# Context tokens first in the compression stage, routing transposes on VectorE, expert scaling on ScalarE

**Profile.** One profiled execution on the slowest core, in us unless ns is written; L12 is line 12 of the kernel. 1 busy time (PEld: TensorE's weight loads), 2 busy tenths in 40 slices (PEclk: granted clock), 3 DMA queues, 4 the chain that ended last, 5 costly groups with the idle time before them and its releaser, 6 DMA issues.

```text
span 6699.7 us, 119466 instructions
## 1 busy us (share of the span) xinstructions
PE 6490.4 (97%) x32812; PEld 5723.5 (85%) x32813; DVE 4641.7 (69%) x10991; ACT 2601.3 (39%) x4522; POOL 2129.9 (32%) x1999
## 2 busy tenths in 40 slices
PE   7989999999999899997999999999999999999998
PEld 6768888888888788886899999999999999999998
DVE  5657777777777644433777777777778777777776
ACT  3456666666666522221223232222223223332322
POOL 0010000100100023333455555555555555555554
PEclk9999999999999999998999999999999999999999
DMA  6442221222122243332555554555555555554553
GB/s 212 181 162 98 82 89 70 81 96 85 61 83 82 69 143 110 105 102 77 142 119 127 121 138 110 128 121 112 128 121 138 129 120 131 138 142 113 129 121 74
DMA packets 526343, 768.84 MB, mean 115 GB/s; under 512 B 217024, under 2 KB 352321, under 8 KB 526146
## 3 DMA queue, kind: packets, MB, share of 16 engines
q1 hardware_dynamic: 253218, 473.89, 20.7%
q0 software_dynamic: 110016, 292.17, 19.9%
q10 hardware_dynamic: 163040, 1.95, 1.6%
HBM read 527.10 MB, written 250.09 MB: 116 GB/s over the span
## 4 chain that ended last, share of the span: by engine, by line
PE 37%; DVE 8%; issue 4%; ACTq 2%; DVEq 2%; ACT 1%; DMA 0%; POOL 0%; SPq 0%; POOLq 0%
PE d_yps L60 4%; PE d_gate L61 4%; PE d_gate L60 4%; PE d_gate L62 4%; PE d_yps L62 4%; PE d_yps L61 4%; DVE d_h L1642 4%; PE d_up L61 4%; PE d_up L60 4%; PE d_up L62 4%; DVE d_w_lo L67 2%; DVEq L1400 1%; DVE d_xT_lo L67 1%; ACTq L1506 1%; ACTq L1400 1%
## 5 line engine op out<-in xcount | busy, mean ns | idle before, releaser
L1455 POOL DMA_INDIRECT d_x<-x1n,d_rows x1088 | 1168.5, 1074 | 357.6 <-issue 347.4
L1642 DVE STREAM_TRANSPOSE d_h<-d_inner 32x96 f32<-32x96 f32 x4352 | 1171.8, 269 | 54.5
L1465 POOL DMA_INDIRECT out_rows<-d_y,d_slots x272 | 460.1, 1692 | 1354.4 <-issue 981.1
L60 PE MATMUL d_gate<-d_w_hi,d_xT_hi 128*128 128x384 f32 x2176 | 739.3, 340 | 64.9 <-DVE d_xT_lo L67 64.4
L61 PE MATMUL d_gate<-d_w_lo,d_xT_hi 128*128 128x384 f32 x2176 | 737.6, 339 | 0.0
L61 PE MATMUL d_up<-d_w_lo,d_xT_hi 128*128 128x384 f32 x2176 | 736.1, 338 | 0.0
L62 PE MATMUL d_gate<-d_w_hi,d_xT_lo 128*128 128x384 f32 x2176 | 736.1, 338 | 0.0
L60 PE MATMUL d_up<-d_w_hi,d_xT_hi 128*128 128x384 f32 x2176 | 734.8, 338 | 0.0
L62 PE MATMUL d_up<-d_w_hi,d_xT_lo 128*128 128x384 f32 x2176 | 734.3, 337 | 0.0
L60 PE MATMUL d_yps<-d_w_hi,d_hT_hi 128*128 128x512 f32 x1632 | 647.6, 397 | 14.3 <-DVE d_hT_lo L67 13.2
L1514 ACT ACTIVATE d_xT_hi<-d_turned 128x512 fp32r<-128x512 f32 x544 | 313.8, 624 | 883.6 <-PE d_up L62 676.6
(11 more groups left out here) (238 smaller groups left out, 14834.6 us busy)
## 6 DMA issues: line engine op xcount, KB each, us to landing
d_raw<-in_L_ffn_gate_proj SPq DMA_DIRECT2D x64, 768.0 KB, 6.2
d_raw<-in_L_ffn_up_proj SPq DMA_DIRECT2D x64, 768.0 KB, 6.8
d_raw<-in_L_ffn_down_proj SPq DMA_DIRECT2D x64, 768.0 KB
outT<-b_out SPq DMA_DIRECT2D x129, 256.0 KB, 2.0
c_raw<-outT SPq DMA_DIRECT2D x124, 256.0 KB, 5.0
b_qc_hi<-qcT_hi SPq DMA_DIRECT2D x32, 768.0 KB, 4.3
b_qc_lo<-qcT_lo SPq DMA_DIRECT2D x32, 768.0 KB, 5.8
d_tokens<-table ACTq DMA_DIRECT2D x1088, 0.5 KB
```

The lines of the kernel that those rows point to most:

```text
L60: pe.matmul(out, lhsT_hi, rhs_hi, start=start, stop=False)
L1455: pool.indirect_dma_start(xg[i % 2][:, n, :], None, x1n.rearrange("t (a d) -> (t a) d", a=QUARTERS), bass.IndirectOffsetOnAxis(rows[i][:, ...
L1465: pool.indirect_dma_start(out, bass.IndirectOffsetOnAxis(slots[i][:, 0:1].bitcast(U32), 0), y[i % 2][:], None, compute_op=ALU.add).then_in ...
L1642: last = dve.transpose(h[j * BLOCK:(j + 1) * BLOCK, :, a * BLOCK:(a + 1) * BLOCK], inner[a * BLOCK:(a + 1) * BLOCK, :] .rearrange("p (c q) ...
```

**Old kernel.**

| what | before |
| --- | --- |
| median of 3 runs (lowest to highest) | 6701.85 us (6701.78 to 6704.06) |
| the profiled execution's own time | 6701.34 us |
| its span from first to last instruction | 6699.7 us |
| mean granted TensorE clock | 0.990 |
| TensorE (PE) busy | 6490.4 us, 97% |
| VectorE (DVE) busy | 4641.7 us, 69% |
| ScalarE (ACT) busy | 2601.3 us, 39% |
| GpSimd (POOL) busy | 2129.9 us, 32% |

**Computes.**

```python
def layer(x, ctx, itok, W):                       # x, ctx: 8 x 512 x 1024
    q, kv = _layernorm(x), ctx
    kv_c, q_c = kv @ W_kvc, q @ W_dq              # to 256 and 384 columns
    k_rope = _rope(kv_c @ W_kr)
    ...                                           # 16 heads; key k is seen where itok - 8 <= k <= itok
    x = x + attention_output @ W_o
    h = _layernorm(x).reshape(4096, 1024)
    p, sel = top_k(softmax(h @ gate_kernel), 8)   # 32 experts
    p = p / sum(p)
    # for each token and each chosen expert e, with weight p_e:
    #   y += p_e * ((silu(h @ gate_proj[e]) * (h @ up_proj[e])) @ down_proj[e])
    return x + y
```

**Change tried.** In `compress`, the context and x change places. The context is loaded, transposed and multiplied first, the weights are loaded and split in another order, the first product of each kind waits chunk by chunk for its transposed input, and the stores and the rotated key product move to other places in the trip. In `project_and_route`, all token tiles but the last are transposed by VectorE (16 block transposes from `xn` to `xnT`) and no longer by TensorE with a copy by ScalarE. In `run_experts`, ScalarE scales both halves of the result, and VectorE's transpose of gathered tokens and its computation of row numbers move from the head of a step to behind the turn of `h`, the transpose for the tile after the next one.

```diff
@@ -169,13 +171,14 @@
         def _(sp):
             def load_x(start):
                 for t in range(LT):
-                    sp.dma_start(raw[0][:, t:t + 1, :], tokens(x, start + t * P, 1)).then_inc(x_in[t], 16)
-
+                    sp.dma_start(raw[1][:, t:t + 1, :], tokens(x, start + t * P, 1)).then_inc(x_in[t], 16)
+
+            sp.dma_start(ident[:], ident_in).then_inc(ident_in_ok, 16)
+            sp.dma_start(raw[0][:], tokens(ctx_in, 0)).then_inc(ctx_loaded, 16)
+            sp.dma_start(wkvc_raw, W_kvc.rearrange("(c p) n -> p c n", p=P)).then_inc(w_in[0], 16)
+            load_x(0)
             for h in range(2):
-                sp.dma_start(wdq_raw[h], W_dq.rearrange("(h c p) n -> h p c n", p=P, h=2)[h]).then_inc(w_in[h], 16)
-            sp.dma_start(ident[:], ident_in).then_inc(ident_in_ok, 16)
-            load_x(0)
-            sp.dma_start(wkvc_raw, W_kvc.rearrange("(c p) n -> p c n", p=P)).then_inc(w_in[2], 16)
+                sp.dma_start(wdq_raw[h], W_dq.rearrange("(h c p) n -> h p c n", p=P, h=2)[h]).then_inc(w_in[1 + h], 16)
             for half in range(2):
                 sp.dma_start(wkr_raw[:, :, half * R:(half + 1) * R],
                              W_kr.rearrange("(c p) n -> p c n", p=P)).then_inc(w_in[3], 16)
@@ -183,32 +186,30 @@
             sp.dma_start(sin[:], sin_in).then_inc(consts_in, 16)
             for free in (qc_free, out_free):
                 sp.sem_inc(free, 1)
-            sp.wait_ge(w_lo, 3)
-            sp.dma_start(raw[1][:], tokens(ctx_in, 0)).then_inc(ctx_loaded, 16)
-            sp.wait_ge(tp_ok, DC)
-            load_x(L)
 
             def trip(b, ahead):
                 nxt = sp.snap(b * L + L) if ahead == 2 else b * L + L
+
+                def store(done, dram, parts, sem):
+                    sp.wait_ge(prod_done, b * NM + done + PB)
+                    for s in range(2):
+                        sp.dma_start(dram[s][b], parts[s][:].bitcast(F32)).then_inc(sem, 16)
+
+                if ahead:
+                    sp.wait_ge(tp_ok, b * NT + DC)
+                    sp.sem_inc(carry, 1)
+                    sp.dma_start(raw[0][:], tokens(ctx_in, nxt)).then_inc(ctx_loaded, 16)
+                store(X0, kvcT, kvc, stored)
                 if ahead:
                     sp.wait_ge(tp_ok, b * NT + NT)
                     sp.sem_inc(carry, 1)
-                    sp.dma_start(raw[1][:], tokens(ctx_in, nxt)).then_inc(ctx_loaded, 16)
-
-                for done, dram, parts, sem in ((QCC, qcT, qc, qc_stored), (QCC + KVCC, kvcT, kvc, stored), (NM, krT, kr, stored)):
-                    if done == NM and ahead == 2:
-                        later = sp.snap(b * L + 2 * L)
-                        sp.wait_ge(tp_ok, b * NT + NT + DC)
-                        sp.sem_inc(carry, 1)
-                        load_x(later)
-                    if done == NM:
-                        sp.wait_ge(qc_stored, b * 32 + 32)
-                        sp.sem_inc(qc_free, 1)
-                    sp.wait_ge(prod_done, b * NM + done + PB)
-                    for s in range(2):
-                        sp.dma_start(dram[s][b], parts[s][:].bitcast(F32)).then_inc(sem, 16)
+                    load_x(nxt)
+                store(KR + 1, krT, kr, stored)
                 sp.wait_ge(stored, b * 64 + 64)
                 sp.sem_inc(out_free, 1)
+                store(NM, qcT, qc, qc_stored)
+                sp.wait_ge(qc_stored, b * 32 + 32)
+                sp.sem_inc(qc_free, 1)
 
             trips(sp, trip)
...
@@ -254,43 +255,42 @@
                 act.activation(hi, whole, ACT.Copy).then_inc(w_hi, 1)
 
             split(0)
+            for n in range(DC):
+                evacuate(0, n)
             split(1)
-            deviation(0)
             split(2)
             split(3)
-            for n in range(DC):
-                evacuate(0, n)
+            deviation(0)
             act.wait_ge(ids_ok, 2)
 
             def trip(b, ahead):
                 def product(m, dst):
                     act.wait_ge(prod_ok, b * NM + m + 1)
-                    if m in (0, QCC):
-                        act.wait_ge(qc_free if m == 0 else out_free, b + 1)
+                    if m in (C0, X0):
+                        act.wait_ge(out_free if m == C0 else qc_free, b + 1)
                     act.activation(dst, prod[m % PB][:], ACT.Copy).then_inc(prod_hi, 1)
 
-                product(0, qc[0][:, 0, :])
-                for n in range(CTX_FIRST):
+                product(C0, kvc[0][:, 0, :])
+                for n in range(X_FIRST):
                     evacuate(b, DC + n)
                 distances(b)
-                product(1, qc[0][:, 1, :])
-                for n in range(CTX_FIRST, DC):
+                product(C0 + 1, kvc[0][:, 1, :])
+                for n in range(X_FIRST, DC):
                     evacuate(b, DC + n)
+                product(X0, qc[0][:, 0, :])
                 if ahead:
-                    deviation(b + 1)
-                product(2, qc[0][:, 2, :])
-                product(QCC, kvc[0][:, 0, :])
-                if ahead:
-                    for n in range(X_FIRST):
+                    for n in range(CTX_FIRST):
                         evacuate(b + 1, n)
-                product(QCC + 1, kvc[0][:, 1, :])
-                if ahead:
-                    for n in range(X_FIRST, DC):
-                        evacuate(b + 1, n)
-                act.wait_ge(prod_ok, b * NM + NM)
-                rope_swap(act, swapped, prod[(NM - 1) % PB]).then_inc(swap_ok, 1)
+                act.wait_ge(prod_ok, b * NM + KR + 1)
+                rope_swap(act, swapped, prod[KR % PB]).then_inc(swap_ok, 1)
                 act.wait_ge(turned_ok, b + 1)
                 act.activation(kr[0][:], turned[:], ACT.Copy).then_inc(prod_hi, 1)
+                product(X1, qc[0][:, 1, :])
+                if ahead:
+                    for n in range(CTX_FIRST, DC):
+                        evacuate(b + 1, n)
+                    deviation(b + 1)
+                product(X2, qc[0][:, 2, :])
 
             trips(act, trip)
 
...
@@ -300,9 +300,9 @@
 
             def transpose(b, n):
                 if n == 0:
+                    pe.wait_ge(ctx_loaded, b * 16 + 16)
+                if n == DC:
                     pe.wait_ge(xn_ok, b * LT + LT)
-                if n == DC:
-                    pe.wait_ge(ctx_loaded, b * 16 + 16)
                 pe.wait_ge(tp_done, b * NT + n + 1)
                 for t in range(LT):
                     mm = pe.transpose(tp[n % TPB][:, t * P:(t + 1) * P],
@@ -312,39 +312,40 @@
             for n in range(DC):
                 transpose(0, n)
             def trip(b, ahead):
-                def product(m, w, rhs, cols, chunks):
+                def product(m, w, rhs, cols, chunks, ready=None):
                     pe.wait_ge(prod_done, b * NM + m + 1)
                     for c in range(chunks):
+                        if ready is not None:
+                            pe.wait_ge(tp_done, b * NT + ready + c + 1 + TPB)
                         mm = split_product(pe, prod[m % PB][:], [w[s][:, c, cols] for s in range(2)],
                                            [rhs[s][:, c, :] for s in range(2)], c == 0, c == chunks - 1)
                     mm.then_inc(prod_ok, 1)
 
-                def compress_x(m):
-                    product(m, wdq, xT[0], slice(m * P, (m + 1) * P), DC)
+                def compress_x(m, place):
+                    product(place, wdq, xT[1], slice(m * P, (m + 1) * P), DC, DC if m == 0 else None)
 
                 def compress_ctx(m):
-                    product(QCC + m, wkvc, xT[1], slice(m * P, (m + 1) * P), DC)
-
+                    product(C0 + m, wkvc, xT[0], slice(m * P, (m + 1) * P), DC, 0 if m == 0 else None)
+
+                pe.wait_ge(w_lo, 1)
+                compress_ctx(0)
+                for n in range(X_FIRST):
+                    transpose(b, DC + n)
+                compress_ctx(1)
+                for n in range(X_FIRST, DC):
+                    transpose(b, DC + n)
                 pe.wait_ge(w_lo, len(pieces))
-                pe.wait_ge(tp_done, b * NT + DC + TPB)
-                compress_x(0)
-                for n in range(CTX_FIRST):
-                    transpose(b, DC + n)
-                compress_x(1)
-                for n in range(CTX_FIRST, DC):
-                    transpose(b, DC + n)
-                compress_x(2)
-                pe.wait_ge(tp_done, b * NT + NT + TPB)
-                compress_ctx(0)
+                compress_x(0, X0)
                 if ahead:
-                    for n in range(X_FIRST):
+                    for n in range(CTX_FIRST):
                         transpose(b + 1, n)
-                compress_ctx(1)
+                pe.wait_ge(prod_done, b * NM + X0 + PB)
+                product(KR, wkr, kvc, slice(0, P), KVCC)
+                compress_x(1, X1)
                 if ahead:
-                    for n in range(X_FIRST, DC):
```

(136 more changed lines are left out.)

**Outcome.** The kernel now needs 0.5% less time.

| | before | after |
| --- | --- | --- |
| median of 5 runs (lowest to highest) | 6702.98 us (6701.78 to 6704.06) | 6669.43 us (6666.45 to 6672.23) |
| ratio, 95% interval | | 0.995, 0.9936 to 0.9965 |
| span of the profiled execution | 6699.7 us | 6667.8 us |
| TensorE, VectorE, ScalarE busy | 6490.4, 4641.7, 2601.3 us | 6462.3, 4650.9, 2752.4 us |

The account below looks back on a forecast made before the run. TensorE, busy in 97% of the span, was taken to bound almost everything the change touches. From 6702 us, 12 us for the first stage and 28 us for routing came off, experts 0, giving 6662 us, range 6641 to 6685.

Parts of the forecast that it names:

- the middle term: Routing: 31 of 32 token turns leave TensorE for VectorE, a gain of 28 us.
- Routing, predicted 28 us: Routing: 31 turns leave TensorE at 0.9 us each; VectorE's 16 transposes, 7 us a tile, fit its idle time.
- First stage, predicted 12 us: First stage: context first saves 6 us net at the start and 6 us from later waits for normalised x.
- a new wait of 13 us: First stage, after the first product: x, normalised behind the context's evacuations and three weight splits, makes TensorE wait about 13 us.
- the later waits for x: First stage, after the start: 6 us gained from 8.6 us of waits, less a longer last store.
- the longer last store: End of the first stage: a cost deducted from the 8.6 us of later waits, leaving 6 us gained.
- Experts, predicted 0 us (give or take 12): Experts: TensorE's shorter waits for x are nearly offset by longer waits for h, so nothing is gained.
- One step held: Experts, around a change of expert: moving the 1.25 us transpose from ahead of the splits removes most of 22.8 us x waits.
- The step that failed: Experts: the transpose between the turn of h and its low part lengthens 13.2 us of waits by nearly what x saves.
- moving one scaling to ScalarE gives nothing: Experts, plain tile: TensorE never waits there, so moving one 0.75 us scaling to ScalarE gains nothing.
- The strongest way to a slower kernel: Experts: the moved transpose finds gathered tokens not landed, delaying h in 272 tiles; 0.2 us each costs 54 us, 6716 in all.
- a whole tile earlier: Experts: the moved transpose was said to come one whole tile sooner, so its gathered tokens might not have landed.

**Why the total was right and two of its parts were not.**

The prediction was 6662 us in a range of 6641 to 6685 us, as 12 us gained in the first stage, 28 us in routing and nothing in the experts. The kernel took 6669.4 us, against 6703.0 us before. Total and range held, but only the middle term was sized right. The first stage gained 15 us more than I gave it, and the experts lost 20 us that I took for nothing. That these two errors nearly cancel is luck: by the first alone the kernel would have taken some 6647 us, by the second alone some 6682 us, each near an end of the range.

**The main cause of the gain is work and waits taken off TensorE in two stages: 31 tile transposes in routing, and waits in the first stage.** With the first stage alone put back, the kernel took 6696.3 us, so that part is worth 26.9 us. With routing alone put back it took 6697.7 us, so that part is worth 28.2 us. With the experts alone put back it took 6649.7 us, so that part costs 19.7 us.

**Routing, predicted 28 us, measured 28.2 us.** The step was: 31 turns leave TensorE at about 0.9 us each, and VectorE can take them because it idles. TensorE was busy for 779.7 of the 780 us from 2350 to 3130 us of the kernel before, and VectorE for 320.5 us, so each turn was on the path. VectorE's 16 transposes took 7.18 us a tile, 0.45 us each, where 0.44 us was estimated from a shorter and a longer one. They leave VectorE idle still, here 5.63 us ahead of the residual:

```profile
2891.55 0.69 DVE L1216 TENSOR_TENSOR c_x<-c_x,c_acc 128x512 f32<-128x512 f32 x1 [5.63 <-PE c_acc L62]
...
2898.40 7.18 DVE L1244 STREAM_TRANSPOSE c_xnT<-c_xn 32x256 f32<-32x256 f32 x16 [0.35 <-issue]
```

The Trainium skill, page "VectorE: DVE Perf Modes", section "The three transpose paths", says that VectorE's transpose turns 32 x 32 blocks one by one and not a whole 128 x 128. The trace agrees: VectorE took 16 instructions for a tile of 128 x 1024, and 7.18 us. The Trainium skill, same page, section "Rules for kernel authors", sends a 128 x 128 transpose to TensorE where PSUM will do. Here the measurement decides otherwise. A tile cost TensorE some 0.9 us (28.2 us for 31), an eighth of VectorE's time, and yet with TensorE the limit and VectorE idle for more than half of the stage, the way that takes longer made the kernel 28.2 us faster.

**First stage, predicted 12 us, measured 26.9 us.** The steps were: the context fills the wait for x at the start, 6 us net, as a new wait of 13 us opens behind it; the later waits for x give another 6 us. The direction was right, the sizes were not. The one wait of 29.2 us less 13 us would leave 16 us, and what takes the other 10 us was not said. By 60 us the old kernel had started 55 matmuls and 64 transposes, the new one 100 and 76. At 0.232 and 0.115 us each, read from the spacing of starts, that is 11.8 us of work ahead. The new wait was 8.1 us and not 13, and two for the context came ahead of it, 10.7 and 4.7 us:

```profile
10.73 3.65 PE L308 MATMUL a_tp<-a_ident,a_ctx_raw 128*128 128x128 f32 x16 [10.73 <-DMA a_ctx_raw<-in_ctx]
19.12 3.66 PE L308 MATMUL a_tp<-a_ident,a_ctx_raw 128*128 128x128 f32 x16 [4.74 <-DVE a_ctxT_lo L67]
...
36.39 3.56 PE L308 MATMUL a_tp<-a_ident,a_x_raw 128*128 128x128 f32 x16 [8.14 <-DVE a_x_raw L383]
```

These three are 23.6 us. The old kernel waited 29.2, 1.8 and 3.4 us there, 34.4 us in all, so waits make 10.8 us of the head start. From 60 us to the stage's last product the old kernel then took 286.3 us and the new one 264.2 us, 10.3 us less beyond that head start. TensorE's waits in that stretch were 11.9 us before and 6.7 us after, which makes 5.2 us of it; what the other 5 us are is not shown. And the wait for the first queries of attention fell from 17.6 to 15.1 us: I had charged the longer last store as a cost, but it replaced the rotation of the key at the end, which is now done in mid trip. These three make 24.6 of the 26.9 us. How much of the start is the granted clock was not separated: between 35 and 40 us it is 0.76 before and 0.53 after, and between 45 and 50 us 0.79 before and 1.00 after.

**Experts, predicted 0 us (give or take 12), measured 19.7 us lost.** One step held: around a change of expert x is ready sooner, and TensorE's waits for it, without the first of the stage, fell from 22.8 to 9.9 us. The step that failed was that the wait for the low part of h would grow by nearly as much. It grew by 29.8 us, from 13.2 to 43.0, more than twice the 12.9 us that the waits for x lost. Together that is 16.9 us of the 19.7. The 0.75 us of scaling had left VectorE there, but 1.25 us of transpose, 0.19 us of row numbers and a gap of 0.56 us came in. In the gap VectorE loads two numbers into registers to see whether the down weights are due. All of it stands ahead of the low parts that TensorE waits for:

```profile
4800.66 4.51 DVE L1653 STREAM_TRANSPOSE d_h<-d_inner 32x96 f32<-32x96 f32 x16
4805.20 1.25 DVE L1640 STREAM_TRANSPOSE d_turned<-d_x 128x1024 f32<-128x1024 f32 x1
4806.36 0.19 DVE L1633 TENSOR_SCALAR d_rows<-d_tokens,d_quarter 128x4 int32<-128x4 int32 x1
4807.11 3.43 DVE L67 TENSOR_TENSOR d_w_lo<-d_raw,d_w_hi 128x1536 fp32r<-128x1536 f32 x2 [0.56 <-issue]
4810.46 0.55 DVE L67 TENSOR_TENSOR d_hT_lo<-d_h,d_hT_hi 128x384 fp32r<-128x384 f32 x1
```

From the end of the turns of h to the end of h's low part this is 5.84 us. With the expert stage alone put back it is 4.58 us. TensorE's wait in the same tile went from 0.33 to 1.58 us, by the same 1.25 us; first with the expert stage put back, then in the changed kernel:

```profile
4804.86 0.47 PE L60 MATMUL d_yps<-d_w_hi,d_hT_hi 128*128 128x512 f32 x1 [0.33 <-DVE d_hT_lo L67]
```

```profile
4811.25 0.47 PE L60 MATMUL d_yps<-d_w_hi,d_hT_hi 128*128 128x512 f32 x1 [1.58 <-DVE d_hT_lo L67]
```

The Trainium skill, page "TensorE: Matmul & The Clock Gate", section "Architectural detail: the array is 16× 32×32, not 1× 128×128", says that VectorE's queue is strictly first in, first out. The rows agree: h's low part stays last in its row, although the high part it needs was ready at 4805.81 us, five microseconds before the end of the row.

**That moving one scaling to ScalarE gives nothing was wrong both ways.** With the new first stage and routing and the old experts the kernel took 6649.7 us. With only the scaling of the second half moved to ScalarE it took 6668.6 us, 18.9 us more. With only VectorE's new order, the scaling left on VectorE, it took 6840.5 us, 191 us more. Both together cost 19.7 us. So the parts don't add: the move of the scaling is a small loss by itself, and what makes the new order bearable.

**The strongest way to a slower kernel was real, and was avoided by the other half of the change.** I had named it: the moved transpose finds its gathered tokens not landed, in every tile. With the scaling left on VectorE exactly this happened: 406.9 us of waits in 232 tiles. There the scaling stands behind the transpose, GpSimd's add waits for the scaling, the next gathers stand behind the add, and the next transpose waits for them. With the scaling on ScalarE the same waits were 29.6 us in 30 tiles (24.9 us in 25 before). I had also called the transpose "a whole tile earlier". That was misread: it is the same tile's transpose as at the head of the next step, some 2.2 us earlier (in a tile without a change of expert it began 2.23 us after the end of the turns of h before, and it begins at once after them now).

**What stays open.** Why the register loads hide under the scaling but not under a memset in the same place isn't settled. With both scalings on ScalarE and the old order, VectorE stood idle for 1.47 us ahead of the down weights' low parts in the tile looked at, where with the scaling on VectorE it did not. A memset of 0.56 us put there left 1.05 us of the gap and made that kernel 16.8 us slower. The loads moved ahead of the turn of h took the gap with them and made it 59.6 us slower. That the loads make the gap is shown. What lets them run early is not. Nor is it shown why TensorE's waits for x are 9.5 us longer with the old order once ScalarE scales both halves. VectorE's waits for ScalarE's high parts of x grew by 7.4 us in the same two traces, so a later ScalarE is likely there, but no run separates it.

**What to carry to other kernels.**

On a kernel whose limiting engine is always busy, price each part of a change by its own stage: a total near the mark can hide a gain and a loss. A step moved on a helper engine is priced by what then stands behind it up to the result that the limiting engine waits for, idle gaps of register loads included. And ask of a step that looks free whom it releases: here the scaling released an add, the add the next gathers, and these the next transpose.

**What the runs showed of the hardware.**

- VectorE's transpose in float32: 0.28 us for 32 x 96, 0.45 us for 32 x 256, 1.25 us for 128 x 1024 in 32 x 32 blocks. By these three the cost goes by elements per partition, with some 0.2 us for each instruction: from 96 to 256 elements it grows by 0.17 us and from 256 to 1024 by 0.80 us, both about 1.05 us per 1000 elements (an estimate).
- Two register loads on VectorE left it idle for 0.69 to 1.00 us, and with a branch behind them for up to 1.47 us. No idle time showed where a 0.75 us scaling that reads PSUM stood ahead of them. Moved ahead of the turn of h, in 272 tiles, they made the kernel 60 us slower.
